# Row sums by ScalarE's accumulator, and the last context in buffers of its own, ahead of the mixing stage

### What does this kernel compute?

```python
def _L0_cond2_ref(x, embedding, W0, b0, W1, b1, W2, b2, weight, bias_k):
    h = gelu(embedding @ W0 + b0); h = gelu(h @ W1 + b1)
    att = softmax((h @ W2 + b2) / T, axis=-1)
    agg_w = einsum('bk,koi->boi', att, weight[..., 0])
    agg_b = att @ bias_k
    return einsum('boi,bih->boh', agg_w, x) + agg_b[:, :, None]

def _L0_ffn_ref(x, gate, kernel, bias, lora_A, lora_B, lora_A_shared, lora_B_shared):
    base_out = matmul(x, kernel) + bias
    A_eff = einsum('bn,nri->bri', gate, lora_A)          # 16 adapters of rank 32, 8 batches
    B_eff = einsum('bn,nor->bor', gate, lora_B)
    delta = einsum('bor,btr->bto', B_eff, einsum('bri,bti->btr', A_eff, x_flat))
    delta += einsum('or,btr->bto', lora_B_shared, einsum('ri,bti->btr', lora_A_shared, x_flat))
    return base_out + delta

x = x + attention(grouped_conv(x, cond_128, ...), 4-bit weights and scales)  # 32 heads, 8 KV heads
x = x + _L0_ffn_ref(_L0_cond2_ref(x, cond_128, ...), gate, kernel, bias, ...)
```

### Which lines change?

- The sums of the gated `A` over its columns: ScalarE passes `loraA` once more, with `accum_out`, and `gsel` gathers the four columns of sums (4 small matmuls in place of 8); the result lies in `q_bank[2]`, no longer in `q_bank[3]`.
- The row sums of the kernel: a transposed copy `kernT` is loaded over `loraB`, ScalarE sums it along its rows, and VectorE adds that when it copies out the sums. 16 matmuls of 8 columns are gone; the 12 for the adapters' share stay, as `sums_of_b`, in two places.
- The context of the last step is computed after unit 8 of step 30 and copied to `last_ctx`, free columns of `hT_hi` and `hT_lo`.
- The spread of `condT` over `cond_rows` goes from VectorE to GpSimd, by way of a copy on ScalarE.
- `times_kernel(0, 0)` comes before unit 12; `low_rank(0)`, `times_kernel(0, 1)` and `sums_of_b` stand among the units 12 to 15. From `spread_condition(0)` on TensorE's list is as it was.

The declarations of the new semaphores and of `small` (384 columns in place of 256) are left out.

```diff
@@ -130,7 +130,8 @@
         gsel, ones = small[:, 0:64], small[:, 64:192]
         wsum = small[:, 192:224]
         u_diag, u_shared = small[:, 224:240], small[RANK:2 * RANK, 240:248]
-        kern = work[:, 0:2048]
+        sum_a, sum_k, condT = small[:, 248:252], small[:, 252:256], small[0:TILES, 256:384]
+        kern, kernT = work[:, 0:2048], w32[:, 0:2048]
         factorB = work[0:RANK, 2048:6144]
         cond_rows = work[64:64 + TILES, 2048:4096]
         b_rows = work[:, 6144:7168]
@@ -142,6 +143,7 @@
         outside = [part[:, 0:512] for part in w]
         xT = [[part[:, 2048 + 1024 * s:3072 + 1024 * s] for part in kern_parts] for s in range(2)]
         low = [part[:, 4096:4352] for part in kern_parts]
+        last_ctx = [part[:, 4608:6656] for part in kern_parts]
         a_rows = work[:, 5120:6144]
         z_sb = [work[:, 512 * s:512 * s + 512] for s in range(4)]
 
@@ -214,6 +217,9 @@
 
         def scale_of(g, c, kt):
             return scale[:, g * CHUNKS + c, kt:kt + 1]
+
+        def ctx_parts(n):
+            return (ctx_hi, ctx_lo) if n < STEPS - 1 else last_ctx
 
         def context(part, r):
             return part[:, :].rearrange("p (h t b q) -> p t h b q", h=REP, t=TPB, b=BPT)[:, :, :, r, :]
@@ -328,10 +334,11 @@
             sp.wait_ge(scores_done, STEPS)
             sp.dma_start(kern.rearrange("p (t n) -> p t n", t=KT), a["kern"]).then_inc(kern_in, 16)
 
+            sp.wait_ge(fb_done, 2)
+            sp.dma_start(kernT.rearrange("p (t n) -> p t n", t=KT), a["kernT"]).then_inc(kernT_in, 16)
             sp.wait_ge(b_ok, 2)
             for g in range(LGROUPS):
                 if g == 6:
-                    sp.wait_ge(u_done, 1)
                     sp.wait_ge(inside_ok, 1 + KT)
                 for c in range(4):
                     rows = slice(64 * (c % 2) + 8 * g, 64 * (c % 2) + 8 * g + 8)
@@ -516,6 +523,13 @@
             for k in range(KT):
                 inside_group(k)
             pool.wait_ge(inside_ok, 1 + KT)
+            pool.wait_ge(condT_ok, 1)
+            nc.gpsimd.tensor_tensor(
+                cond_rows.rearrange("p (t n) -> p t n", t=TILES),
+                condT.rearrange("p (t n) -> p t n", t=1).to_broadcast([TILES, TILES, P]),
+                ident[0:TILES, 0:TILES].rearrange("p (t n) -> p t n", n=1).to_broadcast([TILES, TILES, P]),
+                ALU.mult).then_inc(cond_ok, 1)
+            pool.wait_ge(cond_ok, 1)
             outside_low(0)
             for i in range(1, PAIRS):
                 if i > 1:
@@ -623,10 +637,11 @@
                                      bias=con[:, ZERO:ZERO + 1]).then_inc(wo_ready, 1)
 
             def context_hi(n, groups=range(BPT)):
-                used(act, out_done, PARTS * n)
+                if n < STEPS - 1:
+                    used(act, out_done, PARTS * n)
                 for r in groups:
                     act.wait_ge(pv_done, BPT * n + r + 1)
-                    nc.scalar.activation(context(ctx_hi, r), bank_thq(r), ACT.Identity).then_inc(ctx_hi_ok, 1)
+                    nc.scalar.activation(context(ctx_parts(n)[0], r), bank_thq(r), ACT.Identity).then_inc(ctx_hi_ok, 1)
 
             def body(n):
 
@@ -725,9 +740,13 @@
             act.wait_ge(v_part, KT * STEPS)
             act.wait_ge(q_part, PARTS * STEPS)
             x_high(0)
+            act.wait_ge(lora_in, 16 * LORA_LOADS)
+            act.wait_ge(scores_done, STEPS)
+            for c in range(4):
+                nc.scalar.activation(work[:, 2048 + c * 512:2560 + c * 512], loraA[:, c * 512:(c + 1) * 512], ACT.Identity,
+                                     accum_out=sum_a[:, c:c + 1]).then_inc(sum_a_ok, 1)
             exps(STEPS - 1)
             copy_v(STEPS - 1)
-            act.wait_ge(lora_in, 16 * LORA_LOADS)
             for c in range(2):
                 nc.scalar.activation(outside[0][64 * c + RANK:64 * c + 2 * RANK, :], sharedB, ACT.Identity)\
                     .then_inc(outside_sh, 1)
@@ -739,6 +758,9 @@
             for j in range(2):
                 nc.scalar.activation(a_rows[:, 512 * j:512 * j + 512], (k_bank, t_bank)[j][:, :],
                                      ACT.Identity).then_inc(a_ok, 1)
+            context_hi(STEPS - 1)
+            act.wait_ge(cond_done, 1)
+            nc.scalar.activation(condT, q_bank[3][0:TILES, 128:256], ACT.Identity).then_inc(condT_ok, 1)
             for j in range(2):
                 act.wait_ge(fb_done, j + 1)
                 act.wait_ge(vt_done, STEPS)
@@ -747,7 +769,10 @@
             x_high(1)
             outside_high(0)
             low_high(0)
-            context_hi(STEPS - 1)
+            act.wait_ge(kernT_in, 16)
+            for k in range(KT):
+                nc.scalar.activation(kernT[:, k * 512:(k + 1) * 512], kernT[:, k * 512:(k + 1) * 512], ACT.Identity,
+                                     accum_out=sum_k[:, k:k + 1]).then_inc(sum_k_ok, 1)
             for i in range(1, PAIRS):
                 z_copy(i - 1)
                 low_high(i)
@@ -901,7 +926,7 @@
             def context_lo(n, groups=range(BPT)):
                 for r in groups:
                     dve.wait_ge(ctx_hi_ok, BPT * n + r + 1)
-                    nc.vector.tensor_tensor(context(ctx_lo, r), bank_thq(r), f32(context(ctx_hi, r)),
+                    nc.vector.tensor_tensor(context(ctx_parts(n)[1], r), bank_thq(r), f32(context(ctx_parts(n)[0], r)),
                                             ALU.subtract).then_inc(ctx_ok, 1)
 
             def add_out(n, g, blk, h, slices=range(KT)):
@@ -995,30 +1020,28 @@
             last = STEPS - 1
             body(last)
             x_low(0)
-            add_last(last - 1, 9, 10)
-            dve.wait_ge(cond_done, 1)
-            nc.vector.tensor_tensor(
-                cond_rows.rearrange("p (t n) -> p t n", t=TILES),
-                q_bank[3][0:TILES, 128:256].rearrange("p (t n) -> p t n", t=1).to_broadcast([TILES, TILES, P]),
-                ident[0:TILES, 0:TILES].rearrange("p (t n) -> p t n", n=1).to_broadcast([TILES, TILES, P]),
-                ALU.mult).then_inc(cond_ok, 1)
-            add_last(last - 1, 11)
+            context_lo(last)
+            add_last(last - 1, 9, 10, 11)
             dve.wait_ge(u_done, 1)
             nc.vector.tensor_tensor(u_diag.rearrange("p (h g) -> p h g", h=2),
-                                    q_bank[3][:, 0:16].rearrange("p (h g) -> p h g", h=2),
+                                    q_bank[2][:, 0:16].rearrange("p (h g) -> p h g", h=2),
                                     con[:, MK8:MK8 + 8].rearrange("p (h g) -> p h g", h=1).to_broadcast([P, 2, 8]),
                                     ALU.mult).then_inc(u_ok, 1)
-            nc.vector.tensor_copy(u_shared, q_bank[3][RANK:2 * RANK, 16:24]).then_inc(u_ok, 1)
-            add_last(last - 1, 12, 13, 14, 15)
+            nc.vector.tensor_copy(u_shared, q_bank[2][RANK:2 * RANK, 16:24]).then_inc(u_ok, 1)
             for c in range(2):
                 dve.wait_ge(outside_sh, c + 1)
                 rows_ = slice(64 * c + RANK, 64 * c + 2 * RANK)
                 nc.vector.tensor_tensor(outside[1][rows_, :], sharedB, f32(outside[0][RANK:2 * RANK, :]),
                                         ALU.subtract).then_inc(shared_ok, 1)
+            add_last(last - 1, 12, 13)
+            low_low(0)
+            add_last(last - 1, 14, 15)
             dve.wait_ge(wsum_done, 1)
-            nc.vector.tensor_copy(wsum, q_bank[3][:, 256:288]).then_inc(wsum_ok, 1)
-            low_low(0)
-            context_lo(last)
+            dve.wait_ge(sum_k_ok, KT)
+            nc.vector.tensor_tensor(wsum.rearrange("p (k g) -> p k g", k=KT),
+                                    q_bank[3][:, 256:288].rearrange("p (k g) -> p k g", k=KT),
+                                    sum_k.rearrange("p (k g) -> p k g", g=1).to_broadcast([P, KT, LGROUPS]),
+                                    ALU.add).then_inc(wsum_ok, 1)
             x_low(1)
             correct(0)
             add_last(last, 0, 1)
@@ -1167,8 +1190,8 @@
                 used(pe, out_added, PARTS * n + u - 1)
                 at = wo[:, h * HID + k * P:h * HID + (k + 1) * P]
                 dst = (s_bank, v_bank)[k % 2][:, :]
-                nc.tensor.matmul(dst, at, ctx_hi[:, h * BLOCK:(h + 1) * BLOCK], start=True, stop=False)
-                nc.tensor.matmul(dst, at, ctx_lo[:, h * BLOCK:(h + 1) * BLOCK], start=False, stop=True)\
+                nc.tensor.matmul(dst, at, ctx_parts(n)[0][:, h * BLOCK:(h + 1) * BLOCK], start=True, stop=False)
+                nc.tensor.matmul(dst, at, ctx_parts(n)[1][:, h * BLOCK:(h + 1) * BLOCK], start=False, stop=True)\
                     .then_inc(out_done, 1)
 
             def context_of(n, tiles=range(TPB), groups=range(BPT)):
@@ -1309,32 +1332,23 @@
                 nc.tensor.transpose(q_bank[3][0:TILES, 128:256], mbias[:, :], ident).then_inc(cond_done, 1)
 
             def sums_of_a():
-                pe.wait_ge(a_ok, 2)
-                pe.wait_ge(cond_ok, 1)
```

(63 more changed lines are left out.)

### Where does the old version spend its time?

How to read it: one execution, slowest core, us unless ns; L and a number is a source line. 1 busy time by engine, 2 the same in 40 slices (tenths; PEclk the granted TensorE clock), 3 DMA queues, 4 the chain that set the end, 5 groups by cost and what they waited for, 6 DMA issues and landing times.

```text
span 906.8 us, 18001 instructions
## 1 busy us (share of the span) xinstructions
PE 882.1 (97%) x6804; PEld 676.0 (75%) x6804; DVE 663.6 (73%) x1015; ACT 655.1 (72%) x1084; POOL 590.2 (65%) x473
## 2 busy tenths in 40 slices
PE   6999799999999999999999999999999999899997
PEld 2345588888888888888888888888888887687775
DVE  1542788888888888888888888888888887837543
ACT  2367688898889888888888888888888887513331
POOL 0305886887788777777887788778877666503341
PEclk9999999999999999999999999999999999979999
DMA  8873232212121213112121212121211113100112
GB/s 311 354 260 127 72 116 72 82 36 71 25 87 41 73 31 87 48 47 65 54 70 24 83 35 71 25 82 35 72 24 24 25 24 124 53 19 24 47 47 70
DMA packets 30486, 68.87 MB, mean 76 GB/s; under 512 B 5136, under 2 KB 10264, under 8 KB 26944
## 3 DMA queue, kind: packets, MB, share of 16 engines
q1 hardware_dynamic: 30400, 67.73, 24.0%
HBM read 46.21 MB, written 4.19 MB: 56 GB/s over the span
## 4 chain that ended last, share of the span: by engine, by line
PE 68%; POOL 20%; issue 4%; ACT 3%; DVE 2%; DMA 1%; SPq 0%; DVEq 0%; POOLq 0%; ACTq 0%
PE bank L1127 13%; PE bank L1128 12%; POOL work L393 11%; POOL work L383 9%; PE bank L1170 8%; PE bank L1171 8%; PE bank L1054 6%; PE bank L1099 5%; PE bank L1194 4%; PE bank L1196 3%; PE bank L1060 2%; ACT work L577 2%; PE bank L1386 2%; PE bank L1181 1%; PE bank L1348 1%
## 5 line engine op out<-in xcount | busy, mean ns | idle before, releaser
L914 DVE SCALAR_TENSOR_TENSOR acc<-bank,wo_scale,acc 128x512 f32<-128x512 f32 x512 | 370.1, 739 | 60.6 <-PE bank L1171 58.1
L568 ACT ACTIVATE bank<-bank,scale 128x512 f32<-128x512 f32 x384 | 237.5, 663 | 41.4 <-PE bank L1128 33.9
L1127 PE MATMUL bank<-hT_hi,w 128*128 128x512 f32 x640 | 259.7, 406 | 3.8 <-ACT bank L584 3.7
L1128 PE MATMUL bank<-hT_lo,w 128*128 128x512 f32 x640 | 250.5, 391 | 0.0
L1170 PE MATMUL bank<-ctx_hi,wo 128*128 128x512 f32 x512 | 203.5, 398 | 3.6 <-DVE acc L914 2.7
L1171 PE MATMUL bank<-ctx_lo,wo 128*128 128x512 f32 x512 | 201.1, 393 | 0.0
L393 POOL TENSOR_TENSOR work<-work,con 128x512 f32<-128x512 f32 x128 | 175.2, 1380 | 9.2 <-DVE work L867 2.1
L1127 PEld LDWEIGHTS bank<-hT_hi,w 128*128 128x128 f32 x640 | 120.3, 188 | 48.0 <-ACT bank L584 13.1
L383 POOL TENSOR_TENSOR work<-work,con 128x512 f32<-128x512 f32 x90 | 116.3, 1292 | 50.9 <-ACT work L577 50.9
L1128 PEld LDWEIGHTS bank<-hT_lo,w 128*128 128x128 f32 x640 | 120.7, 189 | 21.2
L1170 PEld LDWEIGHTS bank<-ctx_hi,wo 128*128 128x128 f32 x512 | 96.3, 188 | 34.6 <-DVE acc L914 9.0
(11 more groups left out here) (132 smaller groups left out, 1241.5 us busy)
## 6 DMA issues: line engine op xcount, KB each, us to landing
acc<-in_x_taps SPq DMA_DIRECT2D x12, 1040.0 KB, 7.3
w<-in_qw SPq DMA_DIRECT2D x48, 256.0 KB, 4.2
work<-plain_k SPq DMA_DIRECT2D x64, 128.0 KB, 2.3
work<-work SPq DMA_DIRECT2D x64, 128.0 KB, 2.3
wo_land<-in_wo SPq DMA_DIRECT2D x8, 1024.0 KB, 5.0
wo_land<-in_x_taps SPq DMA_DIRECT2D x4, 1040.0 KB, 6.8
acc<-in_xT SPq DMA_DIRECT2D x4, 1024.0 KB, 6.7
out_x<-acc SPq DMA_DIRECT2D x7, 512.0 KB, 3.2
```

Source lines behind the costliest of these rows:

```text
L568: nc.scalar.activation(q_bank[h][:, :], q_bank[h][:, :], ACT.Copy, scale=scale_of(n // BLOCKS, C_Q + h, kt)).then_inc(q_scaled, 1)
L914: nc.vector.scalar_tensor_tensor(out=at, in0=(s_bank, v_bank)[k % 2][:, :], scalar=wo_scale[:, bass.ds(g * PARTS + KT * h + k, 1)], in1=at ...
L1127: nc.tensor.matmul(dst[:, :], at, hi, start=kt == 0, stop=False, skip_group_check=kt > 0)
L1128: return nc.tensor.matmul(dst[:, :], at, lo, start=False, stop=True, skip_group_check=kt > 0)
```

### What were the times without the change?

| | |
|---|---|
| time, median of 3 runs | 910.03 us (908.97 to 913.97) |
| the profiled execution: its time | 908.57 us |
| its span | 906.8 us, mean granted clock 0.989 |
| TensorE matmul, busy | 882.1 us (97%) |
| VectorE, ScalarE, GpSimd busy | 663.6 (73%), 655.1 (72%), 590.2 us (65%) |
| chain that ended last, by engine | PE 68%, POOL 20%, issue 4%, ACT 3%, DVE 2% |

### Faster or slower?

Faster: a run takes 1.3% less time than it did.

| | before | after |
|---|---|---|
| time, median | 911.49 us (908.97 to 913.97, 4 runs) | 899.19 us (898.13 to 900.32, 4 runs) |
| ratio, 95% interval | | 0.9865 [0.9832, 0.9899] |
| profiled execution: span, mean granted clock | 906.8 us, 0.989 | 897.7 us, 0.994 |

The medians are 12.3 us apart and the profiled spans 9.1 us. 21 further runs of the kernel before, taken beside the first four experiments, have a median of 908.59 us, which is 9.4 us above 899.19, so the trace's 9 us is the better size. The change is 1.35% faster by its ratio, and 899.19 us lies within the predicted 897.0 to 904.8 us.

What follows compares the result with a forecast made beforehand. TensorE's own list sets the end from the passage on; the spread starts 10.8 us earlier, less 1.5 us for one half-clock stretch, about 9.3 us in all: 900.7 us, range 897.0 to 904.8.

Steps and rivals of the forecast that it cites:

- The passage sets the end, and the list behind it is unchanged: Last scores to first condition spread: what the passage gives up, the end gives up; spread starts 10.8 us earlier.
- The parts of the sum: Passage rebuilt at full clock, TensorE's pieces one after another from 788.3 to 803.1 us; spread starts near 804.4.
- TensorE's wait for the last context: Around 786 us: VectorE takes the last context's low part first, 2.8 us, TensorE mostly idle, to 788.3.
- the 1.5 us set aside for one stretch at half clock: Idle time around 786 us remains, so one short stretch at half clock was expected, costing 1.5 us.
- The bias sums: End of the passage: VectorE's last two adds and the bias sums end near 804.4 us, where the spread starts.
- The clock before the change: Kernel before: clock at 0.50 for most of 792 to 808.7 us, after a stretch with TensorE idle two thirds.
- ScalarE's passes and the transposed load: Loads of the transposed copy and eight new ScalarE passes of about 0.65 us fit in earlier gaps.
- The strongest way to slower: Clock at 0.50 from idle stretch into step 31's last units, doubling some 25 us; about 924 us; slower 0.02.

Runs made afterwards that it cites:

- the first four experiments: Changed kernel with the kernel's row sums back on TensorE (908.13 us), those in one run (910.87), last context late (894.85); kernel before with kernel's sums by ScalarE (902.07).

### Why was the prediction right, and where it was off?

The forecast was 900.7 us from 910.03, 9.3 us less; measured were 899.19 us and, in the traces, 9.0 us less from the first output unit of step 30 to the end. In what follows the passage is the stretch from the last copy of the first pair of tokens on VectorE to `spread_condition(0)`, which TensorE fills with the last units of step 30, the adapters, the row sums and the first products of the last layer.

**Main cause.** The kernel's row sums left TensorE: 32 instructions of 8 columns, 5.8 us busy, in a run of 56 such instructions from 795.2 to 804.9 us. With these sums alone put back, the changed kernel took 908.13 us, 0.9976 of the kernel before, so without their removal the rest of the change gains almost nothing. Of the 9.0 us that this took by the traces, some 3.3 us are the sums' own work at full clock (0.8 to 0.9 us for eight instructions). The larger part is the granted clock: with the sums in two runs of 28 narrow instructions it fell to 0.50 within the first, with TensorE busy throughout, and again behind the second and a wait of 1.13 us, and the clock lost grew from 1.7 to 8.4 us; that reckoning (the clock not granted times the length) rather overstates, and 9.0 less 3.3 leaves 5.7. The same instructions in eight pieces with wide products between them took 902.22 us and lost 5.1 us of clock.

Taken off the kernel before, with nothing else changed, the kernel's row sums gave 5.3 us by the traces (902.07 us). The rest of the change gave the other 3.7 us on top of that, of which 3.4 are clock: the adapters' 24 narrow instructions no longer stand in one run, at the end of which the clock fell a second time, but in two places between wide products, and the trace of the kernel after has no second fall.

**The passage sets the end, and the list behind it is unchanged.** Right. From the spread of the condition to the end it was 91.6 us before and 91.35 after, and the passage shrank from 29.7 to 21.0 us, where the forecast had 20.4 us.

**The parts of the sum.** Two kernel products took 5.7 us (forecast 5.4), the adapters' sums 3.2 us (3.0), units 12 to 15 2.3 us (1.9), the low-rank product 1.0 us (1.0), the sums of A 0.7 us (0.9), TensorE's wait for the last context 2.3 us, foreseen. Factor B took 3.5 us at half clock in place of 1.9; the 1.5 us set aside for one stretch at half clock were 1.7 us. The bias sums, ready by forecast at 804.4 us, were copied by 806.30, mostly for that same clock; the wait for them was 1.13 us.

**The clock before the change.** The half clock in the kernel before was put down to an idle stretch of TensorE ahead of it. That was half the reading. There are two falls: one behind the idle time at 787 to 789 us, back at 1.00 between 796 and 798, and a second from about 799 us, behind some 3.5 us of the narrow matmuls with TensorE busy 2.00 of every 2 us. Busy time by stretch of the kernel before, with the granted clock in the third column from the end:

```profile
792.00:794.00 2.00, 2.00 (x6) 0.97 (x4) 1.43 (x2) 0.56 (x1) 1.27 (x1) 0.50 0.13 25
794.00:796.00 2.00, 2.00 (x12) 1.68 (x10) 1.44 (x3) 0.00 (x0) 1.27 (x1) 0.67 0.14 25
796.00:798.00 2.00, 2.00 (x18) 1.96 (x18) 1.51 (x3) 0.00 (x0) 0.00 (x0) 1.00 0.16 33
798.00:800.00 2.00, 2.00 (x13) 1.96 (x12) 0.00 (x0) 0.00 (x0) 0.00 (x0) 0.68 0.14 25
```

Even the first fall isn't shown to be the idle stretch's alone: 24 narrow instructions (the sums of A, 789.3 to 791.6 us) stand between the two. The forecast's sum was done at full clock, so it held the second fall's gain without naming what removed it: that it came out so near is in this part luck. A kernel in which the narrow matmuls had only been moved would have been forecast wrong by that reading: with the adapters' 24 instructions merely put in one run the changed kernel took 901.59 us and had its half clock behind them. In that run a wait of 1.1 us also precedes the fall, so how much each of the two did stays open there. In the kernel before with its own row sums taken off, the same 24 in one run have no wait behind them, and the clock went from 1.00 to 0.57 at their end all the same.

**The early context.** It was priced by its idle time and the half clock behind it, but the forecast didn't weigh it against the late place, and so didn't say that this part of the change costs time. With the last context put back behind unit 15 the kernel took 894.85 us, the trace from step 30's first unit was 4.1 us shorter, and the clock stayed at 1.00 throughout the passage. Of the 4.1 us, 1.7 are clock and up to 1.1 the wait for the bias sums, which that kernel copies out before VectorE's last two adds and covers with the products behind unit 15; what is left, some 1.3 us at least, is the idle time of 2.33 us less what the late context still waits. Late, its copies are covered by a kernel product of 2.7 us; early, TensorE had two output units left to do and then waited.

**ScalarE's passes and the transposed load.** Harmless, as forecast: the last pass over the transposed copy ended at 802.5 us, before the bias sums' last product at 804.1, and what ended last was VectorE's add of unit 15. The kernel before with only this part of the change took 902.07 us, ratio 0.9915 [0.9886, 0.9944].

**The strongest way to slower**, half clock far into the last units, didn't occur in the change; in a milder form it did when the kernel's sums were put back, where half clock reached from the spread at 812.9 to about 818.6 us.

The Trainium skill, "TensorE: Matmul & The Clock Gate", Part 1, says that a gate sets the clock by how busy the array has been recently, at either half or full rate. The traces agree: 2 us stretches show 0.50 or 1.00, and something between only where it changes. The same page of the Trainium skill, under "HAM oscillation — how this bites in real kernels", puts the falls down to idle gaps. In the kernel after, the fall behind 786 to 788 us fits that in kind (0.12 us busy of 2.00, then 0.55 in the next 2 us), while in the kernel with the sums put back the fall at 798 us came with TensorE busy 2.00 of 2.00 us in each 2 us stretch from 788 us on. The measurement decides: in these records idle time isn't the only way to it. The rows of the kernel after:

```profile
786.00:788.00 2.00, 0.12 (x1) 0.09 (x1) 2.00 (x5) 0.51 (x2) 2.00 (x3) 1.00 0.00 0
788.00:790.00 2.00, 2.00 (x7) 0.69 (x8) 1.14 (x2) 0.27 (x1) 2.00 (x5) 0.55 0.00 0
```

### What carries over to other kernels?

Price narrow matmuls (here 8 columns) at more than their busy time: look at the granted clock of the 2 us stretches in and behind them. Take them off TensorE (here 5.3 to 9.0 us for 32 of them, by what else the kernel has), or lay wide products between them (3.8 us by the traces). When a result has to be copied out before TensorE may go on, put its producer where a product of that length stands behind it, even if earlier buffers would let it run sooner.

### What did the runs show of the hardware?

- A fall of the clock needs no idle time in the records: with the kernel's sums put back, TensorE was busy 2.00 of 2.00 us from 788 us on, and the clock went from 1.00 (796 to 798) to 0.54 and 0.50 within a run of 28 instructions of 8 columns that began at 795.67 us.
- The same idle stretch of 2.3 us, ahead of factor B, was followed by half clock in four kernels that had it (0.50 to 0.65 in the 2 us stretch where factor B starts) and none in the profiled execution of the one with the adapters' sums in one run (1.00 from 786 to 804 us).
- ScalarE with an accumulator output leaves a second record per pass, 0.19 to 0.22 us, which overlaps the next pass: the passes over 128x512 start 0.61 us apart.

```profile
773.80 0.65 ACT L746 ACTIVATE work<-wo_land 128x512 f32<-128x512 f32 x1
...
774.32 0.21 ACT L746 ACTIVATION_READ_ACCUMULATOR work<-wo_land 128x1 f32 x1
...
774.41 0.64 ACT L746 ACTIVATE work<-wo_land 128x512 f32<-128x512 f32 x1
```

- The first 60 us had a granted clock of 0.97 in five of the profiled executions and 1.00 in three, whatever the kernel, and step 30 began at 773.3 to 773.8 us or at 771.3 to 771.7. Spans of single executions carry this difference of 2 us, which no part of the change makes.
- The 16x2048 product took 2.28 us on VectorE in the kernel before, with an input in PSUM, and 3.60 us on GpSimd after, with both in SBUF.
